# One semaphore wait fewer per chunk on ScalarE, and mask loads ahead of two loads of k, in an attention loop

## The diff under test

In ACT's loop the wait on `av_done` (PE's multiplication of the chunk that last used the `pair` buffer) is taken out; the wait on `turn_done` (PE's transposes of this chunk) stays. Per pass that is 72 instructions of ACT: 206 in the loop, where there were 278. The copies and exponentials are the same. On SyncE the three mask loads, which stood between the loads for image 2 and those for image 3, now stand ahead of those for image 2, and in the very first pass ahead of those for image 1; what each load waits for is unchanged.

```diff
         def loads(sp, h, g, new_head, first):
             it = h * GI + g
             for b in range(B):
-                if b == 3:
+                if b == (1 if first else 2):
                     for t in range(TG):
                         if not first:
                             sp.wait_ge(score_taken, 2 + SPI * it - UC + 3 * t + 3)
                         sp.dma_start(mask[t][:, :], ...).then_inc(mask_in[t], 16)
...
                         if not (static and not 0 <= it * JPI + j < ITER * JPI):
                             act.wait_ge(turn_done, JPI + it * JPI + j + 1)
-                            act.wait_ge(av_done, it * JPI + j + 1)
                             part = (whole if tj in WHOLE else hi)[tj % PART_RING]
                             act.activation(part[:, :], turn_ps[tj % T_RING][:, :GT], ACT.Identity)\
                                 .then_inc(hi_ok, 1)
```

## What the kernel has to compute

```python
# layer norm of x, then q, k, v of B=4 images, 48*48 = 2304 tokens each, 8 heads of 32 channels
q = x @ Wq + bq
k = (x @ Wk + bk) * scaling
v = x @ Wv + bv
# qr, kr: q and k turned by sin and cos; vr: v
attn = jnp.einsum('bhnd,bhmd->bhnm', qr, kr) + mask     # mask: (8, 2304, 2304), shared by the images
out = jnp.einsum('bhnm,bhmd->bhnd', jax.nn.softmax(attn, axis=-1), vr)
...
# then a 5x5 depthwise convolution of v, an output projection, a graph attention over
# 1048576 edges that gates four experts, and the experts
```

## Where the time went without the edit

| what | value |
|---|---|
| time, median of 3 runs | 6197.18 us |
| profiled execution: its own time, its span | 6216.25 us, 6214.7 us |
| the add and maximum of the scores (L710), first to last start | 481.2 to 3810.5 us |
| busy from 1000 to 2000 us (all attention) | PE 938.93, DVE 894.95, ACT 877.90 us |
| granted TensorE clock from 1000 to 2000 us | 0.99 |
| att_mask loads | 144 of 1152 KB, 5.2 us median to landing, 27.0 us at most |
| att_k loads | 64 of 288 KB |

### One profiled run, no edit

One profiled execution on the slowest core, in us unless ns is written; L12 is line 12 of the kernel. 1 busy time (PEld: TensorE's weight loads), 2 busy tenths in 40 slices (PEclk: granted clock), 3 DMA queues, 4 the chain that ended last, 5 costly groups with the idle time before them and its releaser, 6 DMA issues. The chain is left out here.

```text
span 6214.7 us, 111532 instructions
## 1 busy us (share of the span) xinstructions
PE 5446.0 (88%) x31140; PEld 4065.7 (65%) x31140; DVE 5129.5 (83%) x10720; ACT 3450.6 (56%) x6440; POOL 1125.3 (18%) x1323
## 2 busy tenths in 40 slices
PE   8978999999999999999999997888789999778780
PEld 5645767667766677677776775555478887555570
DVE  5748989889988899899888997999769884777758
ACT  4537888888888888888888885000022222111110
POOL 0001010010110110100101101311100002788810
PEclk9988999999999999999999998999889999888895
DMA  4333122222122221221222112443421112111119
GB/s 126 117 113 90 58 73 70 76 72 67 66 80 73 73 66 66 88 66 63 68 88 71 59 59 63 125 123 115 115 93 47 47 49 102 19 21 19 21 54 344
DMA packets 361677, 498.34 MB, mean 80 GB/s; under 512 B 147912, under 2 KB 282616, under 8 KB 342040
## 3 DMA queue, kind: packets, MB, share of 16 engines
q1 hardware_dynamic: 286840, 405.73, 20.4%
q0 software_dynamic: 38592, 50.29, 3.7%
q10 hardware_dynamic: 35808, 37.59, 1.7%
HBM read 359.84 MB, written 133.64 MB: 79 GB/s over the span
## 5 line engine op out<-in xcount | busy, mean ns | idle before, releaser
L635 PE MATMUL att_turn<-att_ident,att_prob 128*128 128x128 f32 x10368 | 1740.0, 277 | 181.9 <-DVE att_pair L726 170.7
L635 PEld LDWEIGHTS att_turn<-att_ident,att_prob 128*128 128x128 f32 x10368 | 1272.7, 142 | 762.7 <-DVE att_pair L726 441.0
L681 ACT ACTIVATE att_pair<-att_turn 128x384 f16<-128x384 f32 (+1 forms) x3456 | 1598.0, 487 | 299.6 <-PE att_turn L635 178.0
L710 DVE CUSTOM_DVE_ANT_0 att_prob<-att_score,att_mask 128x768 f32<-128x768 f32 x1728 | 1638.6, 948 | 139.8 <-DMA att_mask<-in_mask 120.8
L671 ACT ACTIVATE att_prob<-att_prob,att_neg_max 128x768 f32<-128x768 f32 x1728 | 1607.5, 931 | 176.4 <-issue 119.2
L726 DVE TENSOR_TENSOR att_pair<-att_turn,att_pair 128x384 f16<-128x384 f32 x2880 | 1497.8, 551 | 172.0 <-ACT att_pair L681 170.6
L605 PE MATMUL att_out_ps<-att_pair,att_v 128*96 128x384 f16 x5760 | 1390.8, 329 | 3.4 <-POOL att_v L571 3.4
L622 PE MATMUL att_score<-att_k,att_q 128*128 128x512 f16 (+1 forms) x3456 | 860.0, 331 | 87.2 <-DVE att_row_max L710 38.5
L1430 ACT ACTIVATE gat_hidden<-gat_h_ps,gat_b 128x256 f32<-128x256 f32 x576 | 241.6, 471 | 992.2 <-PE gat_h_ps L1487 992.2
L553 POOL DMA_DIRECT2D scr_att<-att_out x384 | 194.8, 507 | 2873.5 <-ACT att_out L689 2859.4
L605 PEld LDWEIGHTS att_out_ps<-att_pair,att_v 128*96 128x96 f16 x5760 | 678.5, 124 | 20.1 <-POOL att_v L571 3.6
(11 more groups left out here) (231 smaller groups left out, 4586.7 us busy)
## 6 DMA issues: line engine op xcount, KB each, us to landing
att_mask<-in_mask SPq DMA_DIRECT2D x144, 1152.0 KB, 5.2
scr_y<-gat_y SPq DMA_DIRECT2D x144, 256.0 KB
gat_list_space<-scr_y SPq DMA_DIRECT2D x36, 1024.0 KB, 12.1
mix_att<-scr_att SPq DMA_DIRECT2D x50, 384.0 KB
att_q<-scr_q_parts SPq DMA_DIRECT2D x384, 48.0 KB
att_k<-scr_k_parts SPq DMA_DIRECT2D x64, 288.0 KB
scr_att<-att_out POOLq DMA_DIRECT2D x384, 48.0 KB, 2.2
mix_win<-scr_v_pad SPq DMA_DIRECT2D x25, 576.0 KB
```

The lines of the kernel that those rows point to most:

```text
L635: last = pe.transpose(turn_ps[tj % T_RING][:, t * P:(t + 1) * P], prob[tb][:, t, tj * P:(tj + 1) * P], ident[:, :])
L681: act.activation(part[:, :], turn_ps[tj % T_RING][:, :GT], ACT.Identity)\
L710: dve.tensor_tensor_reduce(out=prob[b][:, t, part * KC:(part + 1) * KC], in0=score_ps[k % 2][:, :KC], in1=mask[t][:, part * KC:(part + 1) ...
```

## Expected

Within a pass DVE was taken to set the pace, losing time at pass ends to ACT's copies and the mask. Gains of 95 + 60 + 3, about 158 us, took 6197 to 6040 us, range 5960 to 6140.

## Measured

Faster: a run takes 3.4% less time than it did.

The kernel after took 5988.28 us (median of four runs, 5980.57 to 5989.96), beside 6196.36 us before (four runs, 6194.37 to 6207.1): a ratio of 0.9658 with a 95% interval of 0.9642 to 0.9675, or about 208 us less. The profiled execution took 5987.28 us. The busy time of DVE and ACT is within 21 us of what it was; the span around it shrank.

A forecast was written before the change was run, and what follows sets the result against it.

The forecast's parts named there:

- the ACT part: DVE's 163.1 us of waiting for ACT's copies at pass ends: half to two thirds goes, about 95 us.
- the mask part: Seven mask waits at new heads, 68.8 us together: loading the mask first should free about 60 us.
- the two stops: Around ACT's loop end, 2.07 us at the branch back, then 2.49 us: read as instructions not yet there.
- The slower case that it feared: ACT's shorter loop takes one stop more per pass (97 us), k of image 2 late: about 6290 us; slower, chance 0.04.
- The removed waits themselves: ACT's waits within a pass, each already met by PE's order: removing them is worth little there.
- the case with both stops gone: At ACT's loop end, both stops go: about 160 us from DVE's waiting for ACT, about 5975 us in all.
- more instructions between the jump and the next piece: In ACT's loop of 206 instead of 278 instructions: should keep at least the second stop away.
- The case with both stops kept: At ACT's loop end, neither stop goes: nothing from DVE's waiting for ACT, about 6150 us in all.
- The start: First multiplication waits for v, loaded last: of the 52.0 us mask wait only about 3.4 us is gained.

## Looking back

### Why the prediction was right, and where it was off

The time fell from 6196 to 5988 us where 6040 us was forecast, inside the range, 52 us from its likeliest case. That it lies this near is partly luck: two sizes were off in opposite directions, ScalarE's (ACT's) part by about 70 us too small and the mask part by some 20 to 30 us too large. Point by point:

- **The main cause.** ACT's loop of 278 instructions jumped back to code that was no longer at hand, and each pass fetched it again: two stops of ACT, at the jump and 14 instructions on, and five packets of instructions per pass. After the change one packet came in 2500 us and a pass of the loop (384 query rows, four images) fell from 68.7 to 64.4 us where it does not begin a head. With the wait alone taken out the kernel took 6037.2 us where the kernel before took 6204.64. The prediction read the two stops this way, as instructions that were not there yet. The slower case that it feared, one stop more per pass and about 6290 us, did not come; that the loop moved by 8 took 6291.44 us is a coincidence, with a longer second stop and TensorE's clock at 1.2 GHz for about 6 us of each pass, and no third stop.
- **The removed waits themselves are worth nothing measurable**, as forecast. With the mask loads moved, all 72 waits put back and the loop moved on by 40 instructions the kernel took 5996.6 us, a ratio of 0.9666 [0.9648, 0.9685] beside the change's 0.9658 [0.9642, 0.9675]. Moved by 8 it took 6291.44 us with the same waits and the same length, and not moved 6176.69. So it was the place of the loop in the code that decided, which fewer instructions changed twice over: the loop is 72 shorter, and the pass written out ahead of it lost 42.
- **The size of the ACT part was the step that was off.** The prediction held one of the two stops to be the likeliest rest and took 95 of DVE's 163.1 us of waiting for ACT. Both stops went, 13.6 us of the wait stayed, and the part was worth 2.7% alone, about 167 us at the medians; the case with both stops gone had been put at about 160 us for this part and 5975 us in all. The reasoning that more instructions between the jump and the next piece would hide the second fetch is borne out in direction by the loop moved by 8 (6 instructions in between instead of 14, a stop of 4.14 us), but is not what happened: nothing was fetched. The case with both stops kept was put at 6150 us, where its own terms (60 and 3 us off 6197) give 6134; with the mask loads moved alone the kernel took 6176.69 us.
- **The mask at new heads: forecast 60 us, measured about 28 to 34** for the loads moved alone (medians and ratio, 0.9945 [0.9924, 0.9967]), and 35 by the passes when added to the ACT part (3024.0 to 2989.4 us for 46 passes). The waits did vanish, but other waits lay under them, and in the seven passes that begin a head they came out: with the loads moved alone DVE's waiting for ACT rose by 7 us there and its waiting for PE's scores by 21. The first goes with ACT's stops. The second goes with PE, which at six of the seven new heads stood about 3.4 us ahead of its first score with nothing to wait for (20.3 us in 6 times); the trace has the same six before (23.9 us). The first pass of those six heads still takes 67.7 to 70.2 us, and that of the second head, which PE reaches without a jump back of its outer loop, 64.4 us. The trace points to a fetch here too: in each of the six stops of the kernel after, a packet of the other instruction queue (q8, 16.4 KB) starts 0.3 to 0.4 us after PE stops, and at the second head, where PE does not stop, none moves within 10 us of the jump. No run tried it by moving PE's code.
- **The start gave nothing, close to the 3 us forecast.** DVE's first score came at 452.1 instead of 481.2 us, but its nineteenth, which starts the third image, at 505.8 instead of 508.3, and attention itself began 2.3 us earlier. PE waited 20.7 instead of 3.4 us for v, and DVE 21.5 us for a score: the loads behind are the same bytes as before.

The Trainium skill, page "Runtime: NRT & Kernel Launch", section "Instruction fetch mechanics", says that most engines hold two blocks of 256 instructions and that a taken branch to a block outside that window waits for a DMA fetch. An estimate by its figure: a loop of 278 instructions that begins 14 ahead of a block's end touches three blocks (14, 256 and 8), and one that begins behind it two. The runs agree, with the second stop 14 instructions on before the change, 6 when moved by 8, and no stop when moved by 40; the packets seen carry 8.2 KB, five a pass, and do not show a block's size by themselves. The same section calls the crossing of a block mostly hidden; right after a jump back the trace shows 2.85 us before the change (mean of 46), and 4.14 us with the loop moved by 8, so here the measurement decides.

### What to carry to other kernels

An idle stretch with no releaser that stands at the same instruction of every pass, together with a queue of instruction packets that keeps moving, points to the code of a loop and not to its data; count how many pieces of code the loop touches, not only how long it is. Try it by moving the loop, by more than one distance, before taking real work out of it: moved by 40 instructions the kernel took 5996.6 us and by 8 6291.44, where it took 6176.69 unmoved. A wait that vanishes gives back only what no other wait covers: the mask gave about half of its 68.8 us.

### What the runs showed of the hardware

The second piece of code arrived about 8.3 us after the jump back (medians of 8.2 to 8.4 us over three kernels), with 14 instructions before it or with 6, and the first after about 2.6 us. DVE's loop has 308 instructions, more than ACT's 278, and its jump back cost 0.26 us in both kernels (10.7 us in 41 times before), with no second stop of its own seen and one packet on q14 in 38 passes of the kernel after; length alone does not make a loop stop. A stop of another engine can cost TensorE's clock as well: with the loop moved by 8, PE stood 3.5 us at a stretch in each pass (median of the longest) and its granted clock went to 1.2 GHz for 3.4 or 6.8 us, mostly from within that stop on, 279 us in 46 passes, beside 99 us in the kernel before and 20 us in the kernel after.
